# A selective-scan block on one core: y added two states behind the scans, the gate one state earlier, and nine stages at new places

## The diff under test

PE adds a state two steps behind the scans. The gate goes to the second state of the next batch (step 17 of its own), still behind the second half. Eight other stages move by half a step or so, all but `soft` to an earlier place, and on POOL `shift` goes ahead of the `dbu` of its step.

```diff
-LAG = 3
+LAG = 2
...
-    "hn": (-26, 0), "ht": (-22, 0), ...
-    "silu": (-14, 1), "low": (-12, 0), "soft": (-9, 0), ...
+    "hn": (-26, 0), "ht": (-23, 1), ...
+    "silu": (-14, 1), "low": (-12, 0), "soft": (-9, 1), ...
...
-    "bn_front": (-46, 1), "bn_mid": (34, 1), "gate_y": (18, 2), "take_o": (52, 0), "bn_out": (52, 2),
-    "take_v": (21, 2), "bn_attn": (23, 1),
+    "bn_front": (-46, 1), "bn_mid": (34, 1), "gate_y": (17, 2), "take_o": (52, 0), "bn_out": (52, 2),
+    "take_v": (21, 0), "bn_attn": (23, 1),
...
-    "value": (51, 0), "xproj": (-13, 1), ...
+    "value": (50, 1), "xproj": (-13, 0), ...
...
-POINT_AT = {"log_var": (-39, 0), "rstd": (-39, 1), "shift": (-39, 0)}
+POINT_AT = {"log_var": (-40, 1), "rstd": (-39, 0), "shift": (-40, 0)}
...
+                p = unit_at("shift", t)
+                if p is not None:
+                    shift_of(p)
                 for made in pool_makes_at(t):
                     bc_ready(pool, made)
...
-                p = unit_at("shift", t)
-                if p is not None:
-                    shift_of(p)
                 u = unit_at("dtu", t)
```

More of the change, by code:

```diff
@@ L48 @@
     "dtu": (-6, 0), "x1_add": (30, 0), "out_add": (71, 0),
-    "hn": (-26, 0), "ht": (-22, 0), "conv_out0": (-19, 0), "conv_out1": (-17, 0), "z_out0": (-16, 0),
-    "z_out1": (-15, 0), "silu": (-14, 1), "low": (-12, 0), "soft": (-9, 0), "dtu_copy": (-2, 1),
+    "hn": (-26, 0), "ht": (-23, 1), "conv_out0": (-19, 0), "conv_out1": (-17, 0), "z_out0": (-16, 0),
+    "z_out1": (-15, 0), "silu": (-14, 1), "low": (-12, 0), "soft": (-9, 1), "dtu_copy": (-2, 1),
     "x1_scale": (27, 0), "f_scale": (44, 1), "ft": (47, 1), "key_out": (49, 0), "key_sq": (49, 1),
     "tanh": (50, 1), "o_scale": (69, 0),
-    "bn_front": (-46, 1), "bn_mid": (34, 1), "gate_y": (18, 2), "take_o": (52, 0), "bn_out": (52, 2),
-    "take_v": (21, 2), "bn_attn": (23, 1),
-    "value": (51, 0), "xproj": (-13, 1), "outproj": (20, 0), "dt0": (-11, 0), "dt1": (-10, 0), "front_tr": (-23, 0),
+    "bn_front": (-46, 1), "bn_mid": (34, 1), "gate_y": (17, 2), "take_o": (52, 0), "bn_out": (52, 2),
+    "take_v": (21, 0), "bn_attn": (23, 1),
+    "value": (50, 1), "xproj": (-13, 0), "outproj": (20, 0), "dt0": (-11, 0), "dt1": (-10, 0), "front_tr": (-23, 0),
     "conv0": (-21, 0), "conv1": (-19, 0), "back_tr": (46, 1), "key": (48, 0), "z0": (-17, 1), "z1": (-16, 1),
```

## The computation

```python
def _mamba(x, ...):                       # x: 16 batches, 512 tokens, 128 wide
    xin, z = split(einsum('bld,ed->ble', x, in_proj_w))      # 256 wide each
    xc = silu(causal_depthwise_conv(xin, conv_w, conv_b))
    dt, Bm, Cm = split(einsum('bld,ed->ble', xc, x_proj_w))  # 8, 16, 16
    dt = softplus(einsum('blr,dr->bld', dt, dt_proj_w) + dt_proj_b)
    # per state s of 16: h[l] = exp(dt*A_s)*h[l-1] + dt*xc*B_s[l];  y += h*C_s
    y = selective_scan(xc, dt, -exp(A_log), Bm, Cm, D)       # + xc*D
    return einsum('bld,ed->ble', y * silu(z), out_proj_w)

x = x + layernorm(h0 + _mamba(layernorm(h0)))     # h0 = layernorm(x)
x = x + layernorm(f0 + ...)  # as computed here: a gated FFN of f0 = layernorm(x):
#   o = sigmoid(mix(f0) @ W_r) * (relu(mix(f0) @ W_k)**2 @ W_v)
```

## The kernel as it stood

| what | value |
|---|---|
| median of 3 runs | 1044.56 us (1044.49 to 1044.77) |
| profiled execution, its time | 1042.27 us |
| its span | 1040.5 us |
| DVE busy | 874.8 us (84%) |
| POOL busy | 857.7 us (82%) |
| PE busy | 837.4 us (80%) |
| ACT busy | 700.6 us (67%) |
| TensorE clock granted, mean | 0.957 |
| gate L601 within 400 to 900 us | 9 times, first at 403.2 us, last at 883.4 us |
| PE idle ahead of L711, all of the span | 42.7 us, released by the gate L601 |
| POOL idle ahead of `prod` L312 | 103.4 us, 102.0 of it released by the scans L662 |

### Profiler output for the unedited kernel

How to read it: one execution, slowest core, us unless ns; L and a number is a source line. 1 busy time by engine, 2 the same in 40 slices (tenths; PEclk the granted TensorE clock), 3 DMA queues, 4 the chain that set the end, 5 groups by cost and what they waited for, 6 DMA issues and landing times.

```text
span 1040.5 us, 9074 instructions
## 1 busy us (share of the span) xinstructions
PE 837.4 (80%) x2387; PEld 399.0 (38%) x2387; DVE 874.8 (84%) x948; ACT 700.6 (67%) x1174; POOL 857.7 (82%) x410
## 2 busy tenths in 40 slices
PE   6678886887888888787988978798888879867663
PEld 3233433343433434343443434344343434333241
DVE  4599898898989988898989889898988999899821
ACT  5666666676867766676776677676667768665555
POOL 0399798898979898897979889797988989899811
PEclk9899998999999999999999999999999999999877
DMA  2635343444435445344443535353443444445100
GB/s 66 215 124 172 123 161 135 147 156 142 160 129 162 156 140 174 127 168 143 160 137 131 175 131 173 134 170 126 139 158 132 162 134 161 139 157 162 50 11 31
DMA packets 55893, 144.91 MB, mean 139 GB/s; under 512 B 5114, under 2 KB 22562, under 8 KB 55842
## 3 DMA queue, kind: packets, MB, share of 16 engines
q1 hardware_dynamic: 54466, 144.30, 41.7%
q10 hardware_dynamic: 1376, 0.03, 0.1%
HBM read 139.08 MB, written 5.24 MB: 139 GB/s over the span
## 4 chain that ended last, share of the span: by engine, by line
DVE 27%; PE 27%; issue 18%; ACT 14%; POOL 11%; DMA 1%; POOLq 0%; DVEq 0%; SPq 0%; ACTq 0%
DVE h L662 17%; PE y_acc L715 10%; POOL prod L312 8%; DVE dbu L590 5%; ACT da L518 5%; PE y_acc L711 3%; PE misc L773 3%; PE misc L733 2%; DVE bn L538 2%; PE misc L795 2%; ACT x L389 2%; PE misc L788 2%; POOL dbu L318 2%; DVE yg L601 2%; PE misc L789 1%
## 5 line engine op out<-in xcount | busy, mean ns | idle before, releaser
L312 POOL TENSOR_TENSOR prod<-h,bc 128x1024 f32<-128x1024 f32 x256 | 601.6, 2361 | 103.4 <-DVE h L662 102.0
L662 DVE TENSOR_TENSOR_SCAN h<-da,dbu 128x512 f32<-128x512 f32 x512 | 598.2, 1205 | 97.1 <-ACT da L518 96.0
L715 PE MATMUL y_acc<-prod,ident 128*128 128x512 f32 x1024 | 493.4, 611 | 45.5 <-POOL prod L312 45.4
L518 ACT ACTIVATE da<-dt,neg_a 128x512 f32<-128x512 f32 x512 | 346.7, 685 | 208.1 <-DVE h L662 207.7
L715 PEld LDWEIGHTS y_acc<-prod,ident 128*128 128x128 f32 x1024 | 193.4, 196 | 285.1 <-issue 208.3
L590 DVE TENSOR_TENSOR dbu<-dtu_ps,bc 128x1024 f32<-128x1024 f32 x174 | 208.5, 1199 | 0.0
L318 POOL TENSOR_TENSOR dbu<-dtu,bc 128x1024 f32<-128x1024 f32 x79 | 187.6, 2375 | 3.5 <-DMA bc<-bc_scratch 3.5
L773 PE MATMUL misc<-hT,tap_wT 128*128 128x512 f32 (+3 forms) x256 | 123.7, 601 | 36.5 <-ACT hT L363 36.5
L773 PEld LDWEIGHTS misc<-hT,tap_wT 128*128 128x128 f32 x256 | 48.4, 194 | 104.4 <-issue 55.5
L711 PE MATMUL y_acc<-xz,diag_d 128*128 128x512 f32 x64 | 40.2, 762 | 42.7 <-DVE yg L601 42.7
L750 PE MATMUL misc<-low,dt_wT 128*128 128x512 f32 x64 | 33.5, 610 | 22.6 <-DVE v L609 21.9
(11 more groups left out here) (90 smaller groups left out, 734.6 us busy)
## 6 DMA issues: line engine op xcount, KB each, us to landing
bc<-bc_scratch SPq DMA_DIRECT2D x128, 1024.0 KB, 5.3
xr<-in_L_attn_x SPq DMA_DIRECT2D x16, 256.0 KB, 3.2
out<-o SPq DMA_DIRECT2D x16, 256.0 KB, 5.1
bc_scratch<-low SPq DMA_DIRECT2D x16, 64.0 KB, 4.0
h<-in_L_attn_in_proj_w SPq DMA_DIRECT2D x1, 256.0 KB, 3.7
h<-in_L_attn_out_proj_w SPq DMA_DIRECT2D x1, 128.0 KB
h<-in_L_ffn_W_r SPq DMA_DIRECT2D x1, 64.0 KB
h<-in_L_ffn_W_k SPq DMA_DIRECT2D x1, 64.0 KB
```

Source lines behind the costliest of these rows:

```text
L312: nc.gpsimd.tensor_tensor(prod[:, t % PROD_RING], h[:, t % H_RING], c_row(t), ALU.mult).then_inc(prod_made, 1)
L518: nc.scalar.activation(da[:, half], dt[:, u % 2, half], ACT.Exp, scale=neg_a[:, half, s:s + 1]).then_inc(da_made, 1)
L662: nc.vector.tensor_tensor_scan(h[:, t % H_RING, half], da[:, half], dbu[:, t % DBU_RING, half], 0.0, ALU.mult, ALU.add).then_inc(scanned, 1)
L715: last = nc.tensor.matmul(y_acc[:, half], ident[:], prod[:, t % PROD_RING, half], start=False, stop=(s == S - 1))
```

## Expected

DVE was fullest, its real idle time 97.1 us ahead of scans with late exponentials. Saving 5.4 us less 2 to 2.5, about 3 us a batch, gave 46 us over 15 to 16 batches: 998 us, range 978 to 1024.

## On the chip

Change in run time: -2.2%.

| what | before | after |
|---|---|---|
| median | 1044.53 us (4 runs) | 1021.30 us (4 runs, 1020.19 to 1023.32) |
| ratio, 95% interval | | 0.978 (0.9763 to 0.9797) |
| span of the profiled execution | 1040.5 us | 1019.5 us |
| idle of DVE ahead of the scans | 97.1 us | 74.8 us |
| idle of PE ahead of the additions L715 | 45.5 us | 135.6 us |

The change saved 23.2 us. These are rows of part 5 of the page after, with the idle time ahead and its releaser at the end.

What follows compares the result with a forecast made beforehand.

Steps and rivals of the forecast that it cites:

- The chain from gate to `low` ends before ACT asks for it, and 3.48 us a batch go: Behind the gate: with the gate one state earlier, ACT copies low without waiting and the next scan's 3.48 us lateness disappears.
- Shift ahead of dbu takes away ACT's wait at `x1_scale`, nearly 2 us of which reach the scans: On POOL: the reorder takes 2.3 us out of ACT's 2.31 us wait at x1_scale; nearly 2 us reach the scans.
- DVE then waits about 2 us a batch at the gate, since POOL and PE are no earlier: At the gate: DVE arrives before state 15's sum, needed by about 518.6 and possible at about 518.5; costs about 2 us a batch.
- The way to the other side: PE late with z and state 15; gate and second half's scan wait over 6 us a batch, 1052 us; slower 0.07.

## Review

### Why the prediction was right in its direction and twice too large in its size

The main cause of the measured outcome: the moves beside the gate made the kernel faster by 3.1% (1012.21 us with them alone), and the lag of two gave a part of that back. It put the convolution's and z's matmuls in PE's list behind additions that wait for POOL. With the lag alone put back to three, the kernel took 1009.09 us. With states 5 to 14 added three steps behind the scans, and the last two states one right after the other just ahead of the gate, it took 996.44 us; between that and the changed kernel's 1021.30 us lies what the lag of two costs there, 2.1% by the two ratios (0.978 and 0.9568), as much as the whole change gained.

- *The chain from gate to `low` ends before ACT asks for it, and 3.48 us a batch go.* Right in kind: ACT's idle time ahead of `low` went from 50.7 us to 0.0. Too large in size: 3.48 us was read from one batch. Added up over the timeline before, the scans behind `low` were late by 39.5 us in 14 batches, 2.8 us each; that is 41% of their idle time of 97.1 us, where the forecast had more than half. 1.78 and 3.48 us are the commonest values. Over 15.5 batches the forecast had 54 us there, so this term alone was some 14 us too large, of the 23 us by which the saving was. The two values go with TensorE's granted clock, as the last section shows: the batch that the forecast read was one in which it fell.
- *Shift ahead of dbu takes away ACT's wait at `x1_scale`, nearly 2 us of which reach the scans.* The wait went from 34.7 to 0.4 us. The earlier shift together with the log_var and rstd that it needs, and nothing else moved, gave 1023.60 us (ratio 0.9834), 1.7%.
- *DVE then waits about 2 us a batch at the gate, since POOL and PE are no earlier.* This is the step that failed, in place and in size. In the changed kernel's steady batches the gate itself waits for nothing. ACT waits instead for the two halves of the convolution and for z, and the scans are late by 3.6 us in eight of the twelve batches between 200 and 870 us (0.40, 1.25 and 1.95 us) and by 4.7 us in the other four (2.10, 1.16 and 1.46 us). That is some 48 us in these twelve, where 2 to 2.5 us a batch would have been 24 to 30.
- *Why it failed:* the forecast looked at what the lag does for the last state, and not at what it does to the work between the states. An engine that runs its list in order does at lag two the addition of state t-2 ahead of whatever stands behind it in that step; PE's idle time ahead of additions rose from 45.5 to 135.6 us, and in the batch shown PE worked without a pause from its late addition at 545.61 us up to the gate, so a late start at the convolution was never made good. The Trainium skill, TensorE: Matmul & The Clock Gate, section "Step-by-step: what each phase is for", says that weight loads may be pulled ahead but matmuls stay in program order; the trace agrees, with 1.96 us of idle PE ahead of an addition while a tap whose input was ready stood behind it.
- *The way to the other side* was named rightly as to mechanism (PE late with z and state 15, bound to a prod two states old) but was priced as over 6 us a batch or nothing. It came in part: 3.6 to 4.7 us. It belonged in the sum of the likeliest case.
- The predicted 998 us was the time of a kernel with the wait at the gate and without the waits for the convolution and z. With those taken away by the order of the additions, DVE did wait about 2 us at each gate, and the kernel took 996.44 us. So the wait at the gate was sized about right for that kernel, and the term for PE's order was left out. That the time came so near 998 us is in part luck: the scans' idle time fell there by 75.1 us, where the forecast had 5.4 us a batch, about 84 us, and DVE's wait at the gate grew by 29.6 us, where it had 31 to 39.
- The earlier gate without the lag of two (lag three throughout, all else as changed) took 1009.09 us, against 1012.21 us without the earlier gate; their intervals overlap, so whether it gives anything there stays open. What hT, `soft` and `take_v` give one by one was not tried either.

### What to carry to other kernels

Where an in-order engine both collects results from one engine and feeds another, moving the collection closer to its producer puts every later item of the list behind the producer's newest result; ask of each such item who waits for it. A lag can differ along a period: long where the engine feeds others, short just ahead of the point where the sum is needed. And take the size of a wait from all of its occurrences: here one batch showed 3.48 us where the mean was 2.8 us.

### What the hardware showed that was not expected

In four of the twelve steady batches of the changed kernel TensorE's granted clock fell at the convolution. The columns of this view of PE by stretch are the stretch, its length, PE busy and its instructions, granted clock, DMA share, GB/s:

```profile
484.00:488.00 4.00, 2.04 (x6) 1.00 0.04 8
488.00:492.00 4.00, 4.00 (x11) 1.00 0.82 259
...
540.00:545.00 5.00, 2.84 (x6) 1.00 0.46 143
545.00:548.00 3.00, 2.39 (x4) 0.80 0.46 149
548.00:551.00 3.00, 3.00 (x6) 0.63 0.64 201
551.00:554.00 3.00, 3.00 (x9) 1.00 0.13 22
```

Ahead of it PE had only single additions, with waits of 1.59, 1.78 and 1.96 us between them; in the batch before, with waits of the same length, the clock stayed at 1.00, which is 2.4 GHz. Where it fell, an addition took 2.63 us for 1.98 us and two taps 2.96 us for 1.88 us, and these are the batches in which the scans were late by 4.7 us in place of 3.6. A mean of 0.63 is a stretch spent partly at 1.2 and partly at 2.4 GHz. Over four batches this is some 4.5 us of the whole (1.1 us each), a small part of the miss.

The same stood behind the gate in the kernel before. Of its twelve batches with a gate between 200 and 900 us, six show a mean granted clock of 0.79 to 0.81 over the 8 or 9 us from the gate on: there the D term took 2.42 to 3.39 us, and the scan behind `low` was late by 3.48 us. In the other six the clock stayed at 1.00, the D term took 1.95 or 1.96 us, and the scan was late by 1.78 us (four times) or 1.39 us (twice). Yet PE had sat idle ahead of the D term for about as long in both kinds, 2.3 to 2.6 us but for the last two (1.92 us). Below are the stretch around the D term that began at 524.59 us (busy time of PE, PEld, DVE, ACT and POOL, then granted clock, DMA share and GB/s), and the late scan of the batch before it, whose clock stayed at 1.00:

```profile
524.00:528.00 4.00, 3.41 (x5) 1.52 (x6) 4.00 (x5) 2.35 (x4) 4.00 (x2) 0.62 0.75 255
```

```profile
472.14 1.22 DVE L662 TENSOR_TENSOR_SCAN h<-da,dbu 128x512 f32<-128x512 f32 x1 [1.78 <-ACT da L518]
```

So about 1.7 us of the 3.48 go with the clock, some 10 us over the six batches. In the changed kernel's steady batches PE waits only 0.23 us for the gate, and the D term takes 1.95 or 1.96 us in each of them; no run separates what the shorter wait gave from what the clock gave.
